# VectorE's low parts of y moved ahead of variances, and GpSimd's low parts moved around VectorE's

### What does this kernel compute?

```python
x = _layernorm(x + relu(adj @ x @ W0) * mask)
query, keyt, value = x @ Wq.T + bq, x @ Wk.T + bk, x @ Wv.T + bv
weight = adj * exp(query @ keyt.T)
weight = weight / sum(weight, axis=2)
x = _layernorm(x + weight @ value)
```

### What does the change do?

VectorE's `find_variances` and `add_input` are taken apart. The aggregate and variance of the first pair of the second layer come between queries 1 and 2 of the attention; the first pair's shift comes behind query 3. VectorE then makes r and the statistics of the first half, and in the next turn y's first low part, r's second half, y's second low part, and only then the first layer's variances and the second half's statistics. ScalarE's `normalise` of the first pair moves from the scores to behind y's high parts. On GpSimd the low parts of adj blocks 1 and 2 go ahead of the pows of the first layer, block 3 behind them; the pow of the second layer's first pair goes into the turn before; and `split_x` waits for VectorE's x1t_l of a moved graph. The wait of `reach_x1` ahead of the adj low parts is gone.

```diff
@@ -643,6 +643,8 @@   (ScalarE)
+                if exists(m - 1) and not is_last(m - 1):
+                    normalise(m - 1, 0)
                 if after:
                     scale_x1(m + 1, 0)
                     scale_x1(m + 1, 1)
...
-                        if exists(m - 1) and k < 2:
-                            normalise(m - 1, k)
+                        if exists(m - 1) and k == 1:
+                            normalise(m - 1, 1)
...
-                    if not is_first(m + 2):
+                    if m + 2 > 1:
                         sum_x(m + 2)
                     split_t(m + 2, 1)
                 if after and not is_last(m + 1):
                     split_x1t(m + 1)
+                if is_first(m + 1):
+                    sum_x(m + 2)
@@ -739,16 +742,16 @@   (VectorE)
-            def find_variances(m, pairs):
+            def aggregate(m, pair):
                 dve.drain()
...
+            def find_variance(m, pair):
+                blocks = slice(2 * pair, 2 * pair + 2)
+                reach(dve, mv2_out, m, 2, pair + 1)
+                nc.vector.tensor_scalar(var2[:, blocks], mv2[:, blocks, 1], EPS, None, ALU.add).then_inc(var2_out, 1)
...
+            def split_y(m, fo):
+                reach(dve, yh_out, m, 2, fo + 1)
+                nc.vector.scalar_tensor_tensor(y_l[:, fo, :], psum[:, Y_BANK[fo], :], y_bias[:, fo:fo + 1],
+                                               as32(y_h[:, fo, :]), ALU.add, ALU.subtract).then_inc(yl_out, 1)
...
                 if now:
-                    for fo in range(CHUNKS):
-                        reach(dve, yh_out, m, 2, fo + 1)
-                        nc.vector.scalar_tensor_tensor(y_l[:, fo, :], psum[:, Y_BANK[fo], :], y_bias[:, fo:fo + 1],
-                                                       as32(y_h[:, fo, :]), ALU.add, ALU.subtract).then_inc(yl_out, 1)
-                        if after and fo == 0:
-                            normalise_first(m + 1, 0)
-                            normalise_first(m + 1, 1)
-                elif after:
+                    split_y(m, 0)
+                if after:
+                    add_input(m + 1, 1)
+                if now:
+                    split_y(m, 1)
+                if after:
+                    find_first_variance(m + 1, 0)
+                    first_statistics(m + 1, 1)
+                    find_first_variance(m + 1, 1)
+                if finish:
+                    find_variance(m - 1, 1)
+                if after:
                     normalise_first(m + 1, 0)
                     normalise_first(m + 1, 1)
                 if finish:
-                    find_shift(m - 1, 0)
                     find_shift(m - 1, 1)
...
                         sum_statistics(m, (q,))
+                        if q == 1:
+                            aggregate(m, 0)
+                            find_variance(m, 0)
                         if q == 2 and is_moved(m + 1):
                             split_x1t(m + 1)
-                    find_variances(m, (0, 1))
+                    find_shift(m, 0)
                 if later:
-                    add_input(m + 2)
+                    add_input(m + 2, 0)
+                    first_statistics(m + 2, 0)
                 if is_last(m):
-                    find_variances(m, (0,))
+                    aggregate(m, 0)
+                    find_variance(m, 0)
+                elif now:
+                    aggregate(m, 1)
@@ -1007,19 +1030,24 @@   (GpSimd)
             def turn(m):
-                if exists(m - 1) and not is_last(m - 1):
-                    find_deviation(m - 1, 0)
-                    find_deviation(m - 1, 1)
+                split = exists(m) and exists(m + 2)
+                if split:
+                    split_adj(m + 2, (1, 2))
                 if exists(m + 1):
                     find_first_deviation(m + 1, 0)
                     find_first_deviation(m + 1, 1)
-
-                    reach_x1(pool, m + 1)
-                if exists(m) and exists(m + 2):
-                    split_adj(m + 2, (1, 2, 3))
+                if exists(m - 1) and not is_last(m - 1):
+                    find_deviation(m - 1, 1)
+                if split:
+                    split_adj(m + 2, (3,))
                 if exists(m + 1):
                     add_bias(m + 1)
+                if exists(m) and not is_last(m):
+                    find_deviation(m, 0)
                 if exists(m + 1) and exists(m + 3):
+                    if is_moved(m + 1):
+
+                        reach(pool, x1tl_out, m + 1, 2, 2)
                     split_x(m + 3)
                     split_adj(m + 3, (0,))
```

More of the change, by code:

```diff
@@ L681, in turn @@
                             split_weights(k - 1)
-                        if exists(m - 1) and k < 2:
-                            normalise(m - 1, k)
+                        if exists(m - 1) and k == 1:
+                            normalise(m - 1, 1)
                     split_weights(BLOCKS - 1)
                 if is_last(m):
-                    normalise(m - 1, 0)
                     normalise(m - 1, 1)
@@ L740, in sum_statistics @@
                     nc.vector.bn_stats(stats2[:, q, :], sums(m)[:, q, :])
-            def find_variances(m, pairs):
+            def aggregate(m, pair):
                 dve.drain()
[L744 to L751, removed]
+                for q in (2 * pair, 2 * pair + 1):
+                    last = nc.vector.bn_aggr(mv2[:, q, :], stats2[:, q, :])
+                last.then_inc(mv2_out, 1)
+            def find_variance(m, pair):
+                blocks = slice(2 * pair, 2 * pair + 2)
+                reach(dve, mv2_out, m, 2, pair + 1)
+                nc.vector.tensor_scalar(var2[:, blocks], mv2[:, blocks, 1], EPS, None, ALU.add).then_inc(var2_out, 1)
             def find_variance_of(m, q):
@@ L764, in find_shift @@
                                                ALU.mult, ALU.mult).then_inc(shift2_out, 1)
[L766 to L782, removed]
@@ new lines, in add_input @@
+            def add_input(m, half):
+                blocks = slice(2 * half, 2 * half + 2)
+                reach(dve, o_mm, m, 2, half + 1)
+                nc.vector.scalar_tensor_tensor(r[:, blocks, :].rearrange("p k f -> p (k f)"),
+                                               psum[:, O_BANK[half], :], 0.0,
+                                               xin[:, m % 2, blocks, :].rearrange("p k f -> p (k f)"),
+                                               ALU.max, ALU.add).then_inc(r_out, 1)
@@ new lines, in first_statistics, with find_first_variance @@
+            def first_statistics(m, half):
+                reach(dve, r_out, m, 2, half + 1)
+                for k in (2 * half, 2 * half + 1):
+                    nc.vector.bn_stats(stats1[:, k, :], r[:, k, :])
+                dve.drain()
+                for k in (2 * half, 2 * half + 1):
+                    last = nc.vector.bn_aggr(mv1[:, k, :], stats1[:, k, :])
+                last.then_inc(mv1_out, 1)
+            def find_first_variance(m, half):
+                blocks = slice(2 * half, 2 * half + 2)
+                reach(dve, mv1_out, m, 2, half + 1)
+                nc.vector.tensor_scalar(var1[:, blocks], mv1[:, blocks, 1], EPS, None, ALU.add).then_inc(var1_out, 1)
```

### What does the profiler show before the change?

One profiled execution on the slowest core, in us unless ns is written; L12 is line 12 of the kernel. 1 busy time (PEld: TensorE's weight loads), 2 busy tenths in 40 slices (PEclk: granted clock), 3 DMA queues, 4 the chain that ended last, 5 costly groups with the idle time before them and its releaser, 6 DMA issues.

```text
span 438.7 us, 7801 instructions
## 1 busy us (share of the span) xinstructions
PE 413.7 (94%) x2576; PEld 372.4 (85%) x2576; DVE 372.3 (85%) x918; ACT 291.5 (66%) x597; POOL 236.4 (54%) x306
## 2 busy tenths in 40 slices
PE   7999989999999999989899999998999999899994
PEld 6888978889798897978879798897978889798994
DVE  4888788988888899788998888899788997889786
ACT  3777657595766858667495775858576595763664
POOL 3375564755737665664746737665474747622211
PEclk9999999999999999999999999999999999999998
DMA  7811312515233152512515134152422515020102
GB/s 248 295 53 46 117 53 77 162 34 160 64 94 133 44 154 70 160 61 62 174 32 162 61 93 137 44 149 73 124 96 51 188 34 161 13 85 1 49 0 97
DMA packets 33656, 42.86 MB, mean 98 GB/s; under 512 B 5328, under 2 KB 20944, under 8 KB 33616
## 3 DMA queue, kind: packets, MB, share of 16 engines
q1 hardware_dynamic: 33040, 41.84, 30.8%
q10 hardware_dynamic: 576, 0.52, 0.4%
HBM read 26.61 MB, written 8.39 MB: 80 GB/s over the span
## 4 chain that ended last, share of the span: by engine, by line
PE 56%; DVE 34%; issue 3%; DVEq 2%; ACT 2%; DMA 1%; POOL 1%; POOLq 0%; ACTq 0%
PE psum L382 19%; PE psum L406 18%; PE psum L475 15%; DVE x1t_l L787 6%; DVE y_l L841 4%; DVE r L770 4%; DVE u L734 3%; DVE stats L776 3%; DVE stats L740 3%; DVEq L777 2%; DVE var L751 2%; DVE mv L779 2%; PE psum L368 1%; DVE mv L746 1%; DMA adj<-in_adj_t 1%
## 5 line engine op out<-in xcount | busy, mean ns | idle before, releaser
L965 POOL TENSOR_TENSOR adj_l<-adj,adj_h 128x256 fp32r<-128x256 f32 x112 | 91.9, 853 | 33.1 <-issue 33.1
L1006 POOL TENSOR_TENSOR x1b<-x,bv 128x256 f32<-128x256 f32 x64 | 45.2, 741 | 69.0 <-DVE wgt_l L869 67.8
L958 POOL TENSOR_TENSOR x_l<-xin,x_h 128x256 fp32r<-128x256 f32 x56 | 50.2, 928 | 46.8 <-ACT x_h L575 46.8
L475 PE MATMUL psum<-v_l,wgt_h 128*128 128x258 f32 x240 | 67.7, 282 | 0.0
L475 PE MATMUL psum<-v_h,wgt_l 128*128 128x258 f32 x240 | 67.7, 282 | 0.0
L475 PE MATMUL psum<-v_h,wgt_h 128*128 128x258 f32 x240 | 67.6, 282 | 0.0
L382 PE MATMUL psum<-x1t_h,y_h 128*128 128x512 f32 x120 | 48.0, 400 | 16.0 <-DVE y_l L841 16.0
L579 ACT ACTIVATE adj_h<-adj 128x512 fp32r<-128x512 f32 x64 | 40.1, 633 | 23.9 <-DMA adj<-in_adj_t 22.5
L895 DVE TENSOR_TENSOR wgt<-wgt,adj 128x512 f32<-128x512 f32 x60 | 53.1, 902 | 2.0 <-ACT wgt L678 2.0
L613 ACT ACTIVATE x<-r,shift,mrstd 128x256 f32<-128x256 f32 x60 | 31.5, 590 | 34.1 <-DVE shift L801 34.1
L869 DVE TENSOR_TENSOR wgt_l<-wgt,wgt_h 128x512 fp32r<-128x512 f32 x60 | 48.8, 813 | 1.5
(11 more groups left out here) (121 smaller groups left out, 1154.6 us busy)
## 6 DMA issues: line engine op xcount, KB each, us to landing
adj<-in_adj_t SPq DMA_DIRECT2D x64, 256.0 KB, 5.1
xin<-in_x SPq DMA_DIRECT2D x15, 512.0 KB, 3.2
out<-yout SPq DMA_DIRECT2D x15, 512.0 KB, 6.1
x1t_f<-x1s SPq DMA_DIRECT2D x224, 32.0 KB, 1.9
xin<-in_x ACTq DMA_DIRECT2D x4, 128.0 KB, 5.9
wq_f<-in_wq_bq SPq DMA_DIRECT2D x1, 258.0 KB, 5.8
wgt<-in_w SPq DMA_DIRECT2D x1, 256.0 KB, 5.4
wgt<-in_wk SPq DMA_DIRECT2D x1, 256.0 KB, 5.5
```

The source lines that it names most:

```text
L475: last = nc.tensor.matmul(psum[:, q_bank(m)[q], 0:VCOLS], st[:, k, q * P:(q + 1) * P], mv[:, k, :], start=(k == 0 and n == 0), stop=(k == ...
L958: last = nc.gpsimd.tensor_tensor(x_l[:, k, :], xin[:, m % 2, k, :], as32(x_h[:, k, :]), ALU.subtract)
L965: last = nc.gpsimd.tensor_tensor(adj_l[:, k, cols], adj[:, m % RING, k, cols], as32(adj_h[:, k, cols]), ALU.subtract)
L1006: last = nc.gpsimd.tensor_tensor(x1b[:, m % 2, k, :], x1[:, k, :], bv[:, :], ALU.add)
```

### How long did it take before?

| what | us |
|---|---|
| median of 3 runs (lowest to highest) | 438.85 (437.53 to 438.97) |
| the profiled execution's time | 440.54 |
| its span | 438.7 |
| PE busy | 413.7 (94%) |
| DVE (VectorE) busy | 372.3 (85%) |
| ACT (ScalarE) busy | 291.5 (66%) |
| POOL (GpSimd) busy | 236.4 (54%) |

### What happened to the run time?

Slower: a run takes 1.9% more time than it did.

The changed kernel takes 447.24 us (446.99 to 447.68, 4 runs) against 438.91 us (437.53 to 439.69, 4 runs) on the same chip: a ratio of 1.0194, 95% interval 1.0167 to 1.0221. The profiled execution's span went from 438.7 to 445.6 us, with the granted clock at 0.996.

A forecast was written before the change was run, and what follows sets the result against it. TensorE was taken as the busy engine, held up each turn by the first scores matmul's wait for y_l. After x1's later transpose, about 0.5 us a turn stays, over 14 turns 7 us: 432 us, 424 to 441.

The forecast's parts named there:

- the delay of x1 was set against slack: Transpose of x1 at 221.9 to 223.2 instead of 221.00; about 1.9 us slack used up, 0.3 to 1.6 us given back.
- the turn read: The turn shown before the change: second y_l at 218.97, transpose at 221.00, 1.66 us to win.
- y_l early, TensorE's wait gone: VectorE, y_l ahead of the second half's statistics: both low parts at about 217.3, y_h at about 216.1, TensorE's stall gone.
- The bound of 16.0 us for the gain: First scores matmul's wait for the second y_l, 16.0 us in 14 waits: the most to win in steady turns.
- x1t_l got faster: On VectorE, x1t_l undisturbed was expected to end near 211.5 instead of 211.96.
- The price of GpSimd's work from the end of x1t_l to the pow: GpSimd's x_l and three adj_l blocks take 7.3 to 8.6 us, so first rstd1 starts at 218.8 to 220.1.
- the other side that the prediction named: GpSimd slow, VectorE blocked on rstd1 and rstd2, exp late; each turn 0.3 us longer, 443 us; slower by over 0.3%: 0.21.

### Why was the prediction wrong?

**The main cause.** The prediction said 432 us, faster; the kernel took 447.24 us, slower by 1.9% than before. The new order on GpSimd puts the low parts of adj blocks 1 and 2 ahead of the first layer's pows. With block 2 alone put back behind them, the kernel took 439.96 us, a ratio of 1.0001 to the kernel before: undoing that one placement gives back the whole measured loss. It does so as a sum, with turns 0.11 us shorter than before (26.30 us) and the first transpose of x1 3.3 us later. Beside it a second chain held y's high parts back and hid the gain of the new order: with adj block 3's high part also moved behind y_h on ScalarE, the kernel took 431.63 us, 1.6% faster than before. That second edit alone left it at 444.88 us.

**The step that failed: the delay of x1 was set against slack.** The prediction said that the transpose of x1 would come later, that attention's slack of about 1.9 us would be used up, and that of the 1.66 us that TensorE waited for y_l in the turn read 0.3 to 1.6 us would be given back in the same turn. These figures do not come out of each other: the transpose was put 0.9 to 2.2 us later, which less 1.9 us leaves at most 0.3 us. And there was much less slack. In the kernel before, the chain of waits of a turn does not pass the transpose. It runs through TensorE's scores, t and attention, and then through VectorE's list to y_l (start, us, what):

```profile
192.97 5.73 PE psum L382 x24
198.70 5.44 PE psum L406 x24
204.14 4.33 PE psum L475 x36
...
219.06 0.67 DVE y_l L841
...
219.87 5.71 PE psum L382 x24
```

So x1 had some room. VectorE, whose list goes on from the transpose to v_l, the attention's weights and its sums, had to wait there for TensorE's attention:

```profile
DVE rsum L727 <- PE psum L475: 6.6, 29, 0.3
```

That is about 0.5 us a turn, an estimate of the room. In the changed kernel no such wait is left. From the transpose's start to x1t_l took 15.4 us in nearly every turn before and 14.8 us after, whenever the transpose came: beyond the room, what it loses the next transpose loses too, and the chain of waits now passes it in every turn. So the turn is the sum of three parts in a ring: transpose to first y_l, y_l to the scaling of x1, and 2.18 us to the next transpose. The change shortened the first from 23.18 to 20.54 us and lengthened the second from 1.04 to 4.11 us: 0.43 us more a turn, where the prediction had 0.5 us less.

**Why the second part grew so much.** 3.62 us of it is VectorE's own new order: between the first y_l and the first layer's shift now stand r's second half, the second y_l, a variance, and the second half's statistics. The rest is GpSimd. In the chain of one turn x1t_l ended at 349.68, x_l and three adj blocks ran to 356.76, and only then came the pow. From that transpose (333.60) to the scaling of x1 (357.93) this chain is 24.33 us, with 2.18 us behind it a turn of 26.5 us, already longer than the 26.41 us of before, however early y_l is. GpSimd's adj_l also stops small VectorE instructions: the variance of 128 by 2 that took 0.74 us at 222.53 ended just as adj_l did. Group of the variances in the changed kernel:

```profile
L789 DVE TENSOR_SCALAR var<-mv 128x2 f32<-128x2 f32 x32 | 9.5, 297 | 0.7 <-DVE mv L783 0.2
```

and with adj block 2 behind the pows:

```profile
L789 DVE TENSOR_SCALAR var<-mv 128x2 f32<-128x2 f32 x32 | 5.6, 176 | 0.7 <-DVE mv L783 0.2
```

How much of the 7.3 us is the pow's place in GpSimd's list, and how much this blocking, was not separated; one edit takes both away.

**The second failed step: y_l early, TensorE's wait gone.** The prediction put both low parts at about 217.3 in the turn it read, because y_h had been made early enough there. In the changed kernel 10.2 of the 16.0 us of TensorE's wait stayed. Counted from the transpose, the second y_l did come earlier, at 21.8 us on average instead of 24.4; 217.3 in the turn read would have been 23.2. But TensorE too was ready for its scores earlier, at 21.9 us instead of 24.1, so y_h had to be earlier than the prediction read it. ScalarE's list has the four high parts of adj ahead of y_h; their loads are issued by the sync engine behind 16 square moves of about 0.6 us, which start when the transpose ends. The sync engine's timeline of the changed kernel:

```profile
201.35 11.31 SPq L268 DMA_DIRECT2D x1t_f<-x1s  x16
212.71 2.02 SPq L243 DMA_DIRECT2D adj<-in_adj_t  x4
```

The four loads were landed, and the last high part begun, only at 219.36, so y_h ran at 219.90, though the last matmuls of its first bank had started at 217.77 and taken 0.62 us:

```profile
217.77 0.62 PE L340 MATMUL psum<-x1t_l,wqk_h 128*128 128x512 f32 x2
```

This chain isn't new. Before, the loads were issued just as long behind the transpose (11.5 to 12.5 us from its start, 11.5 to 12.9 after), and y_h came at about 20.3 us, when TensorE had its product; after, it comes at 19.0 to 20.9 us, while VectorE is ready for y_l at 19.6 us. The change uncovered it. That the moves delay the loads is read from the queue's timeline; taking the moves off that queue was not tried. With adj block 3's high part behind y_h, VectorE's wait for y_h fell from 15.1 to 4.5 us.

**The turn that was read was not the usual one.** It lasted 26.89 us with 1.66 us of TensorE's wait, and its x1t_l took 2.40 us; the mean turn of before is 26.41 us, the mean wait 1.14 us (16.0 us in 14), and x1t_l took 1.82 us in the median turn.

**What was right.** The bound of 16.0 us for the gain held: with both edits 7.6 us were won and 0.9 us of that wait was left. x1t_l got faster, 1.28 us instead of 2.40 in the turns compared, better than I assumed. The price of GpSimd's work from the end of x1t_l to the pow, put at 7.3 to 8.6 us, measured 7.1 us. And the other side that the prediction named, GpSimd's late pow lengthening every turn through x1t_l, is the loop that counts; I gave it 0.3 us a turn and 443 us, and a chance of one in five. The two chains together made 0.43 us a turn, and the program's head added 2.5 us.

**The head shows the same order.** In the kernel before, GpSimd makes one block's low parts ahead of the pows that lead to the first transpose of x1:

```profile
30.84 1.44 POOL L965 TENSOR_TENSOR adj_l<-adj,adj_h 128x256 fp32r<-128x256 f32 x2
32.23 1.36 POOL L987 TENSOR_TENSOR rstd<-var,neg_half 128x2 f32<-128x2 f32 x2
```

and three in the changed kernel, where the chain of waits runs through them:

```profile
29.95 4.23 POOL L988 TENSOR_TENSOR adj_l<-adj,adj_h 128x256 fp32r<-128x256 f32 x6
34.14 1.35 POOL L1010 TENSOR_TENSOR rstd<-var,neg_half 128x2 f32<-128x2 f32 x2
```

From the start of x_l ahead of them to the transpose it is 8.1 us before (27.53 to 35.64) and 11.0 us after (27.15 to 38.14). With block 2 put back, with or without the edit on ScalarE, it is still 10.3 us: there the second pow waits 0.5 us for VectorE's variance, and the first transpose comes at 37.7 to 39.0 us. How much of the rest is block 1's place and how much VectorE's order was not tried.

**Busy shares did not show it.** TensorE's busy time rose from 413.7 to 422.4 us while the kernel got slower, and it was 417.6 us in the fastest of these kernels. The Trainium skill's page "Perfetto Trace Analysis", section "Identifying the Most-Contended Engine", warns that the busy share of matmuls is not a good measure of how close a kernel is to its roofline; these numbers agree.

### What carries over to other kernels?

In a software pipeline, find the rings that close from one turn to the next (here one through TensorE's scores and y_l, and two through the transpose of x1) and add up the parts of each from one occurrence to the next before pricing a reordering: a delay in a ring is absorbed only as far as that ring is shorter than the turn, here by about 0.5 us. When one arm of the ring is shortened, look at once for the arms that end just behind it, also those that run through a DMA queue and through another engine's fixed list. Undo parts one at a time and together: here the single edits gave 2.4 and 7.3 us, both together 15.6 us, since two arms were almost equally long.

### What did the hardware show that I had not expected?

VectorE instructions of a few numbers can cost as much as a tile beside GpSimd: a 128 by 2 variance took 0.74 us behind an adj_l that had just begun, and the next one 0.17 us with GpSimd idle, and the whole group of 32 went from 9.5 to 5.6 us when one adj block was moved. The Trainium skill's page "SBUF — State Buffer", section "Who interferes with whom", says that GpSimd's pair of SBUF ports is shared with VectorE, and that where a VectorE instruction uses that pair, as one of the variance's kind (tensor_scalar) can, whichever of the two issues first holds it to its end and the other waits. The trace agrees: the held variance started at 222.53 and ended at 223.27, where the adj_l ahead of the pow ended at 223.24. It works in the other direction as well: x_l on GpSimd took 741 ns each where it waited for VectorE's x1t_l to end, and 852 ns without that wait.

The last of a turn's four adj loads took 4.0 to 7.3 us to land in different turns of these runs. The changed kernel's longest turn, 27.8 us, is the one with its longest landing, 7.25 us; what the loads collide with was not isolated.
